# Two chained attention layers in 128 units: another order of the work behind the last unit's scores

**Profile.** The page is one execution under the profiler, slowest core; times in us unless marked ns, Lnnn a source line. Parts: engine busy times, 40 slices in busy tenths (PEclk is TensorE's granted clock), DMA queues, the critical chain, the costliest instruction groups (busy, mean ns, idle before and its releaser), DMA issues.

```text
span 2090.2 us, 104085 instructions
## 1 busy us (share of the span) xinstructions
PE 2017.1 (97%) x44544; PEld 1735.1 (83%) x44544; DVE 1570.1 (75%) x2002; ACT 1366.0 (65%) x1849; POOL 1442.9 (69%) x744
## 2 busy tenths in 40 slices
PE   6899999999999999999999999999999999999973
PEld 6778888888888888888888888888888888888862
DVE  4666877877877877877877877877777877777866
ACT  4555666666676666666666666666766766666653
POOL 4556677677676777677676676677677676677753
PEclk9999999999999999999999999999999999999986
DMA  3232333333333343333333333333333333333322
GB/s 114 66 93 70 100 93 93 108 113 95 105 113 96 105 113 98 103 113 99 102 113 102 99 113 104 96 113 105 96 113 107 97 110 112 89 113 114 97 72 106
DMA packets 246430, 212.31 MB, mean 102 GB/s; under 512 B 48768, under 2 KB 180352, under 8 KB 246400
## 3 DMA queue, kind: packets, MB, share of 16 engines
q1 hardware_dynamic: 246400, 211.88, 35.3%
HBM read 111.16 MB, written 33.55 MB: 69 GB/s over the span
## 4 chain that ended last, share of the span: by engine, by line
PE 81%; POOL 5%; DVE 5%; issue 5%; ACT 3%; POOLq 0%; DMA 0%; DVEq 0%; ACTq 0%; SPq 0%
PE scores L273 29%; PE proj L273 29%; PE scores L336 8%; PE att L379 8%; PE att L357 3%; PE proj L357 3%; DVE total L603 2%; POOL soft L763 2%; POOL res L780 1%; ACT soft L467 1%; POOL soft L757 1%; DVE stats L629 1%; POOL rstd L788 1%; ACT res L480 1%; DVE o_lo L578 1%
## 5 line engine op out<-in xcount | busy, mean ns | idle before, releaser
L757 POOL TENSOR_TENSOR soft<-soft,top 128x1024 f32<-128x1024 f32 x256 | 487.8, 1905 | 411.6 <-DVE top L599 411.6
L763 POOL TENSOR_TENSOR soft<-soft,inv_total 128x1024 f32<-128x1024 f32 x256 | 487.8, 1906 | 140.9 <-DVE inv_total L607 140.6
L591 DVE TENSOR_TENSOR soft<-scores,key_neg 128x1024 f32<-128x1024 f32 x256 | 312.3, 1220 | 192.0 <-PE scores L336 155.5
L603 DVE TENSOR_REDUCE total<-soft 128x16 f32<-128x1024 f32 x256 | 312.3, 1220 | 74.5 <-ACT soft L467 67.3
L273 PE MATMUL proj<-ctx_hi,w_in_lo 128*128 128x512 f32 x1024 | 340.8, 414 | 10.9 <-DVE w_in_lo L687 10.7
L463 ACT ACTIVATE softT<-att 128x1024 f32<-128x1024 f32 x128 | 131.1, 1025 | 296.8 <-PE att L357 296.8
L273 PE MATMUL proj<-ctx_hi,w_in_hi 128*128 128x512 f32 x1024 | 324.0, 398 | 0.0
L273 PE MATMUL proj<-ctx_lo,w_in_hi 128*128 128x512 f32 x1024 | 322.7, 396 | 0.0
L599 DVE TENSOR_REDUCE top<-soft 128x16 f32<-128x1024 f32 x256 | 312.4, 1220 | 8.8
L474 ACT ACTIVATE o_hi<-att,bias_in 128x512 fp32r<-128x512 f32 x256 | 162.0, 684 | 225.6 <-PE att L379 225.6
L467 ACT ACTIVATE soft<-soft 128x1024 f32<-128x1024 f32 x256 | 270.5, 1057 | 50.8 <-POOL soft L757 48.3
(11 more groups left out here) (47 smaller groups left out, 3436.4 us busy)
## 6 DMA issues: line engine op xcount, KB each, us to landing
v<-v_new SPq DMA_DIRECT2D x512, 128.0 KB, 2.5
ctx_raw<-ctx_dram SPq DMA_DIRECT2D x64, 512.0 KB, 5.6
mask<-mask_dram SPq DMA_DIRECT2D x128, 256.0 KB, 3.5
x_raw<-x_dram SPq DMA_DIRECT2D x64, 512.0 KB, 4.1
out_dram<-res SPq DMA_DIRECT2D x64, 512.0 KB, 2.7
key_mask<-mask_dram SPq DMA_DIRECT2D x128, 64.0 KB, 2.7
res<-w_in_t_dram SPq DMA_DIRECT2D x2, 768.0 KB, 5.8
res<-w_out_t_dram SPq DMA_DIRECT2D x2, 256.0 KB, 4.6
```

The costliest lines, as they stand in the source:

```text
L591: nc.vector.tensor_tensor(soft[l][:, hf].rearrange("p r c g k -> p r (c g k)"), scores[:, :, hf * cols:(hf + 1) * cols], key_neg[:, hf].re ...
L603: nc.vector.reduce_sum(total[:, l, hf, :], per_softmax(soft[l][:, hf]), AX.X).then_inc(totalled, 1)
L757: nc.gpsimd.tensor_tensor(per_softmax(soft[l][:, hf]), per_softmax(soft[l][:, hf]), top[:, l, hf, :].unsqueeze(2).to_broadcast([P, SOFTMAX ...
L763: nc.gpsimd.tensor_tensor(per_softmax(soft[l][:, hf]), per_softmax(soft[l][:, hf]), inv_total[:, l, hf, :].unsqueeze(2).to_broadcast([P, S ...
```

**Old kernel.**

| what | value |
|---|---|
| median of 3 runs | 2091.4 us (2090.69 to 2093.24) |
| profiled execution, its own time | 2092.29 us |
| its span in the profile | 2090.2 us |
| TensorE matmul busy | 2017.1 us (97%) |
| VectorE busy | 1570.1 us (75%) |
| GpSimd busy | 1442.9 us (69%) |
| ScalarE busy | 1366.0 us (65%) |
| chain that ended last, by engine | PE 81%, POOL 5%, DVE 5%, issue 5%, ACT 3% |
| end of the last matmul, from the timeline | 2064.3 us |

**Task.**

```python
def _chunk_attn(q, k, v, masks, W_in, b_in, W_out, b_out):   # q = k = v = ctx_4096
    ...
    scores = jnp.einsum('bnqhd,bnkhd->bnhqk', qh, kh) * scale
    scores = scores + jnp.where(km[:, :, None, None, :] > 0, 0.0, NEG)
    attn = jax.nn.softmax(scores, axis=-1)
    out = jnp.einsum('bnhqk,bnkhd->bnqhd', attn, vh).reshape(N, T, C)
    out = out @ W_out.T + b_out
    return out.transpose(0, 2, 1) * masks
...
out = _chunk_attn(q, k, v, masks, W_in, b_in, W_out, b_out) + x
mu = jnp.mean(out, axis=2, keepdims=True)
var = jnp.mean(jnp.square(out - mu), axis=2, keepdims=True)
return (out - mu) * jax.lax.rsqrt(var + EPS)
...
x = layer 0 of (x, ctx_4096, mask)
x = layer 1 of (x, ctx_4096, mask)
```

**Change tried.** TensorE attends units 125 and 126 one after the other, and then projects both. Unit 126's attended values are split into `ctx_hi` and `ctx_lo`, which no later projection reads, and its output goes to score banks 0 and 1 instead of 2 and 3. ScalarE's and VectorE's work behind the last scores is put in the matching order. The last addition of x moves from GpSimd to VectorE. Layers 0 and 1 are aggregated apart, each with its own inverse deviation; ScalarE normalises layer 0 of blocks 60 to 62 and VectorE that of block 63 alone. The last four stores are issued in another order. Inside the loops the instructions and their order stay; helper functions are only cut differently.

```diff
+        def attended(u):
+            return (ctx_hi, ctx_lo) if isinstance(u, int) and u == UNITS - 2 else (o_hi, o_lo)
+        def out_bank(u, m):
+            return scores[:, m if isinstance(u, int) and u == UNITS - 2 else 2 + m, :]
...
@@ sync @@
+                store_out(BLOCKS - NB // 2 + b, last_norm1_done, b + 1)
                 store_out(BLOCKS - NB + b, norm1_done, BLOCKS - NB + b + 1)
-                store_out(BLOCKS - NB // 2 + b, last_norm1_done, b + 1)
...
@@ tensor, fill_out @@
-                if exists(u + 2, UNITS):
-                    pe.wait_ge(masked, 2 * u + 6)
+                if exists(u + 1, UNITS):
+                    pe.wait_ge(masked, 2 * u + 6 if exists(u + 2, UNITS) else 2 * UNITS)
                 else:
                     pe.wait_ge(w_taken, 2 * u - 1 + m)
                 pe.wait_ge(o_lo_stored, 2 * u + 2)
-                passes(scores[:, 2 + m, :],
+                hi, lo = attended(u)
+                passes(out_bank(u, m),
...
@@ tensor, behind the loop @@
-            pe_block(BLOCKS - 1)
-            for l in range(LAYERS):
-                if l == 1:
-                    for hf in range(HALVES):
-                        transposes(UNITS - 1, 1, hf)
-                attend(UNITS - 2 + l, l)
+            i = BLOCKS - 1
+            pe_unit(i, 0)
+            for hf in range(HALVES):
+                transposes(UNITS - 2, 0, hf)
+            score(UNITS - 1)
+            for u in (UNITS - 3, UNITS - 2):
+                attend(u, u % 2)
+            for u in (UNITS - 3, UNITS - 2):
                 for m in range(KT):
-                    fill_out(UNITS - 2 + l, l, m)
+                    fill_out(u, u % 2, m)
+            for hf in range(HALVES):
+                transposes(UNITS - 1, 1, hf)
+            attend(UNITS - 1, 1)
+            for m in range(KT):
+                fill_out(UNITS - 1, 1, m)
...
@@ scalar, behind the loop @@
-            act_block(BLOCKS - 1, n, norm0=True, norm1=True)
+            i, u = BLOCKS - 1, UNITS - 1
+            act_unit(i, 0, n, norm0=True, norm1=True)
+            for hf in range(HALVES):
+                store_softT(u - 1, 0, hf)
+            store_o_hi(u - 2, 1)
+            normalise(0, i - 1 - LAG, n - 1, 0, norm0_done)
+            exponentials(u, 1, 0)
+            normalise(0, i - 1 - LAG, n - 1, 1, norm0_done)
+            normalise(1, i - RES_RING, n - 1, 0, norm1_done)
+            exponentials(u, 1, 1)
+            store_o_hi(u - 1, 0)
+            normalise(1, i - RES_RING, n - 1, 1, norm1_done)
             for m in range(KT):
-                normalise(1, BLOCKS - 1 - RES_RING, n - 1, m, norm1_done)
-                normalise(0, BLOCKS - 1 - LAG, n - 1, m, norm0_done)
-            store_o_hi(UNITS - 2, 0)
+                normalise(0, i - LAG, n - 1, m, norm0_done)
             for hf in range(HALVES):
-                store_softT(UNITS - 1, 1, hf)
-            store_o_hi(UNITS - 1, 1)
+                store_softT(u, 1, hf)
+            store_o_hi(u, 1)
+            for i in range(BLOCKS - NB, BLOCKS - 1):
+                for m in range(KT):
+                    normalise(0, i, n, m, norm0_done)
             for i in range(BLOCKS - 2 * NB, BLOCKS - NB):
                 for m in range(KT):
-                    normalise(1, i, n, m, norm1_done)
+                    normalise(1, i, n + 1, m, norm1_done)
...
@@ vector, behind the loop @@
-            dve_block(BLOCKS - 1, NB - 2, norm0=True, norm1=True)
+            last, u = BLOCKS - 1, UNITS - 1
+            dve_block(last, NB - 2, norm0=True, norm1=True, layers=[0])
+            for hf in range(HALVES):
+                mask_scores(u, 1, hf)
+                maxima(u, 1, hf)
             for g in range(KT):
-                store_o_lo(UNITS - 2, 0, g)
-            dve.wait_ge(res1_added, BLOCKS - LAG)
-            statistics(1, BLOCKS - 1 - LAG, NB - 1)
-            dve.wait_ge(x_added, BLOCKS - 1)
-            take_out(0, BLOCKS - 1)
+                store_o_lo(u - 2, 1, g)
+            for hf in range(HALVES):
+                sums(u, 1, hf)
+                invert(u, 1, hf)
             for g in range(KT):
-                store_o_lo(UNITS - 1, 1, g)
-            dve.wait_ge(x_added, BLOCKS)
-            statistics(0, BLOCKS - 1, NB - 1)
-            aggregate(n, [0, 1], (4 * n + 2) * NB)
-            for b in range(NB):
-                normalise(0, BLOCKS - NB + b, n, norm0_done)
-            take_out(1, BLOCKS - 1)
-            dve.wait_ge(norm0_done, BLOCKS)
+                store_o_lo(u - 1, 0, g)
+            dve.wait_ge(x_added, last)
+            statistics(0, last - 1, NB - 2)
+            dve.wait_ge(res1_added, last - ATT_RING)
+            take_out(1, last - 1)
+            take_out(0, last)
...
+            nc.vector.tensor_tensor(res[:, last % RES_RING], masked_out[:], x_raw[:], ALU.add).then_inc(last_x_added, 1)
+            dve.wait_ge(last_x_added, 1)
+            statistics(0, last, NB - 1)
+            aggregate(n, [0], 2 * BLOCKS + 2 * (BLOCKS - 2 - LAG))
+            dve.wait_ge(res1_added, last - LAG)
+            statistics(1, last - 1 - LAG, NB - 2)
+            for g in range(KT):
+                store_o_lo(u, 1, g)
+            normalise(0, last, n, last_norm0_done)
+            dve.wait_ge(res1_added, last - LAG + 1)
+            statistics(1, last - LAG, NB - 1)
+            aggregate(n + 1, [1], 2 * BLOCKS + 2 * (BLOCKS - LAG))
+            take_out(1, last)
+            dve.wait_ge(last_norm0_done, 1)
             dve.wait_ge(w_taken, 2 * UNITS)
...
             for b in range(NB - 1):
+                if b == 1:
+                    dve.wait_ge(last_res1_added, 1)
+                    statistics(1, last, NB - 1)
                 dve.wait_ge(res1_added, BLOCKS - NB + b + 1)
                 statistics(1, BLOCKS - NB + b, b)
-            dve.wait_ge(last_res1_added, 1)
-            statistics(1, BLOCKS - 1, NB - 1)
-            aggregate(BATCH, [1], 4 * BLOCKS)
+            aggregate(n + 2, [1], 4 * BLOCKS)
...
@@ gpsimd, behind the loop @@
             add_residual(BLOCKS - 1 - LAG)
-            add_x(BLOCKS - 1, recycled=True)
-            inverse_std(n, 0, 2)
-            with pool.Fori(BLOCKS - NB, BLOCKS - 1) as i:
+            inverse_std(n, 0, 1, BLOCKS - NB, 0)
+            inverse_std(n + 1, 1, 2, 0, BLOCKS - 2 * NB)
+            for i in range(BLOCKS - NB, BLOCKS - 1):
                 add_residual(i)
-            inverse_std(BATCH, 1, 2)
+            inverse_std(n + 2, 1, 2, 0, BLOCKS - NB)
```

More of the change, by code:

```diff
@@ L159, in build_attention @@
         stats_done, aggregated, var_ready = sem("stats_done"), sem("aggregated"), sem("var_ready")
+        last_x_added, last_norm0_done = sem("last_x_added"), sem("last_norm0_done")
         last_res1_added, last_norm1_done = sem("last_res1_added"), sem("last_norm1_done")
@@ L316, in fill_out @@
                 pe.wait_ge(o_lo_stored, 2 * u + 2)
-                passes(scores[:, 2 + m, :],
+                hi, lo = attended(u)
+                passes(out_bank(u, m),
                        [(w[:, k, m * P:(m + 1) * P], o[:, k, :]) for w, o in
-                        ((w_out_lo[l], o_hi), (w_out_hi[l], o_lo), (w_out_hi[l], o_hi)) for k in range(KT)],
+                        ((w_out_lo[l], hi), (w_out_hi[l], lo), (w_out_hi[l], hi)) for k in range(KT)],
                        w_filled)
@@ L382, in attend, with pe_unit @@
                 mm.then_inc(att_filled, 1)
+            def pe_unit(i, l):
+                u = 2 * i + l
+                if exists(u - 1, UNITS):
+                    for hf in range(HALVES):
+                        transposes(u - 1, 1 - l, hf)
+                score(u)
+                if exists(u - 2, UNITS):
+                    attend(u - 2, l)
+                if l == 1:
+                    pe.wait_ge(ctx_lo_ready, i + 2)
+                for m in range(KT):
+                    for bank in range(2):
+                        fill_qk(u + 1, 1 - l, m, bank)
+                for half in range(HALVES):
+                    fill_v(u + 1, 1 - l, half)
+                if exists(u - 2, UNITS):
+                    for m in range(KT):
+                        fill_out(u - 2, l, m)
             def pe_block(i):
                 for l in range(LAYERS):
-                    u = 2 * i + l
-                    if exists(u - 1, UNITS):
-                        for hf in range(HALVES):
[L389 to L393, removed]
-                        if l == 1:
[L396 to L404, removed]
+                    pe_unit(i, l)
             pe.wait_ge(w_lo_ready, 1)
@@ L419, in _ @@
                 pe_block(i)
-            pe_block(BLOCKS - 1)
-            for l in range(LAYERS):
-                if l == 1:
-                    for hf in range(HALVES):
-                        transposes(UNITS - 1, 1, hf)
-                attend(UNITS - 2 + l, l)
-                for m in range(KT):
-                    fill_out(UNITS - 2 + l, l, m)
+            i = BLOCKS - 1
```

(118 more changed lines are left out.)

1 line of the change is left out of this document (removed).

**Forecast.** No engine is full in the tail; its chain of waits bounds it, with GpSimd's additions bounding the normalisation. Gains of 4.7 and 6.7 us sum to 11.4, so 2091.4 becomes 2080.0 us, range 2074.5 to 2086.

**Outcome.** The kernel now needs 0.57% less time.

The changed kernel takes 2077.85 us (median of 6 runs, 2076.78 to 2080.76), the kernel before 2090.39 us (median of 6, 2087.76 to 2093.24) beside it. The ratio is 0.9943 with a 95% interval of 0.9932 to 0.9954, so the kernel is faster by 12.5 us at the medians, 0.57%.

The account below looks back on a forecast made before the run.

Parts of the forecast that it names:

- only the tail changes: Whole kernel: loops over the blocks unchanged, a difference only behind the last unit's scores, where the kernel before needs 61.8 us.
- The first term: Tail, attention chain: unit 126 attended right behind 125 with its own split buffers, projections back to back; 4.7 us gained.
- The 1.5 us taken back for a second stall: Tail, attention chain: 1.5 us deducted because attention behind scores had stalled 3.12 us and a second one now follows.
- the second term: Tail, unit 127's split values to last statistics: 21.1 us becomes 14.4, VectorE normalising one block; 6.7 us gained.
- the additions bound this part: Tail, normalisation: GpSimd's three additions of 2.34 us, 7.0 in all, set the time, standing behind the new aggregation.
- the 10.4 us behind the last statistics stay: End of the tail: the 10.4 us from the last statistics to the kernel's end stay unchanged.
- long straight-line code might stall the engines at six places: Tail chain: 3.12 us stalls at six places, 18.7 minus 11.4, give about 2098.7 us; slower kernel's chance 0.02.

**Why the prediction was right.**

The forecast was 2080.0 us within 2074.5 to 2086, and faster; 2077.85 us was measured. The change gains in the tail behind the last unit's scores alone, counted from their start: 63.4 us before and 48.5 after, 14.9 less. Two causes carry it. The other order of attention, split and projection, with unit 126's own buffers, VectorE's addition of x and the other order of the last stores, gives 7.8: with these alone the kernel took 2083.59 us beside 2091.61 before. The other 7.1 come from keeping VectorE's normalisation of layer 0 out of GpSimd's additions, which held it back. ScalarE's share, three of the four blocks, does most of it: it gives 5.7 us added alone to the kernel before (2085.42 us), and 6.4 behind the other order. Aggregating the layers apart then adds 0.7 (without it the changed kernel took 2077.05 us), but in a kernel in which VectorE normalises all four blocks it gives 4.5 by itself (tails of 55.6 and 51.1 us), and ScalarE's share then adds 2.5, which the medians don't show (2077.62 and 2077.85 us).

**That only the tail changes.** Right. The traces of the two kernels and of the five kernels with a part of the change start the last scores between 2024.45 and 2026.77 us, with no visible relation to the tail.

**The first term, 4.7 us for the attention chain.** The prediction put unit 126's attention into TensorE's idle time and let the two projections follow each other. That was right, the size too small. The last attention ended 21.7 instead of 29.8 us behind the start of the last scores, 8.1 us earlier, where 6.2 had been reconstructed and 4.7 was counted. The 8.1 us have three parts. The first projection starts 1.5 us earlier, with unit 126's attention already done: VectorE splits unit 125's values ahead of its sums and is ready after 8.4 instead of 11.9 us, a part of the new order that the prediction does not name and that no run tried alone. The 3.7 us between the two projections are gone. About 2.9 us are the clock: the 24 matmuls took 9.8 us before, in two pieces with TensorE idle ahead of each, the first at a granted clock of 0.51, and 6.9 us in one piece at 0.83.

The 1.5 us taken back for a second stall, like the 3.12 us inside unit 125's attention, were not needed: that stall stayed as it was (3.04 us), and unit 126's attention waited 2.31 us for VectorE's split of unit 125 instead. With the same buffers for both units, though, a stall of 2.15 us did turn up in the last attention, so the doubt was not empty. VectorE gave 1.6 of the 8.1 us back: it is at statistics when the last attention is ready, and the split values follow after 3.7 us, not 2.2. Counted to the split values, where the second term begins, the first term is 6.5 us.

**The second term, 6.7 us for the normalisation.** Right in its chain, off in one size. From the last split values to the last statistics it was 14.4 us in the sum and 13.2 in the trace, 21.1 before, so 7.9 us gained. VectorE's normalisation of one block had been put at a quarter of 9.89, 2.5 us; it takes 1.00. The 9.89 us for all four were not the cost of the eight instructions but of their place between GpSimd's additions: five took 0.53 to 0.55 us and three 2.57 to 2.60, each of the three starting just behind an addition. Left on VectorE with GpSimd idle, all eight take 3.73 us. The Trainium skill has this rule (SBUF — State Buffer, section "Who interferes with whom"): VectorE in its two-port mode and GpSimd exclude each other for a whole instruction; a VectorE instruction with two inputs from SBUF collides with GpSimd's reads. This trace agrees: three of eight instructions end 0.3 us behind the end of the addition (2.34 to 2.35 us long) that had begun just before them. In which mode an instruction ran, no row says. The aggregation and inverse deviation took 1.8 instead of 2.3 us, and GpSimd's three additions 7.97 instead of 7.0, with VectorE's own addition of 1.23 us among them.

**That the additions bound this part.** Right: VectorE waits 0.98 us for the last of them before the last statistics. They are also why aggregating apart is worth so little: layer 1's aggregation stands ahead of them on GpSimd, and layer 0's own aggregation makes the last split 0.8 us later, so the additions start only 0.7 us earlier than behind a joint one. With VectorE normalising all four blocks, the same aggregation is what keeps the additions off it.

**That the 10.4 us behind the last statistics stay.** Nearly: 9.9 us. The changed kernel and the four others with its order of the last stores show 9.8 to 9.9, the two with the old one 10.4. The order of the stores is the likely reason; it wasn't tried alone.

**That long straight-line code might stall the engines at six places, the way to a slower kernel.** It didn't. In the last block and the tail, TensorE's pauses for nothing that the trace shows are 2.16, 1.73 and 3.04 us, against 1.59, 1.90 and 3.12 before. A fourth, 1.57 us before the last attention in both, carries the same mark in the trace, but ends 0.1 us behind ScalarE's copy of the last probabilities.

The two terms in the trace are 6.5 and 7.9 us and the stores' 0.5, 14.9 us in all, against 11.4 forecast and 12.5 measured at the medians. So both terms were short, and the sum stands nearer to the medians than to the trace: the profiled execution of the kernel before was 1.9 us over its median and that of the changed kernel 1.1 under. Executions of the kernel before scatter over 5.5 us (2087.76 to 2093.24), so that the medians gave 12.5 and not 14.9 is probably scatter, and that the forecast came so near to them is in part luck.

**What to carry to other kernels.**

In the tail of a pipelined kernel, lay out each engine's queue as it stands and put ready work into the waits of the engine that the others follow. Here one attention moved ahead of one projection, with buffers that nobody used any more, closed 3.7 us and kept the clock up for another 2.9, and a split moved ahead of a sum made room for it.

Before a long run of VectorE instructions is taken at its mean, look at the shortest and the longest. Here a median of 0.54 us with a maximum of 2.6 us meant that some were held behind GpSimd, and the cure was another engine or another time, not less work.

A run with one part undone shows what the part adds to the others, not what it is worth by itself. Undoing the separate aggregation cost 0.7 us with ScalarE's share in place and 4.5 us without it. Where two parts may cure the same wait, measure all four combinations.

**What the runs showed of the hardware.**

- GpSimd and VectorE held each other back in both directions. VectorE's addition of two float32 tiles (128x1024) takes 1.23 us where it doesn't wait, and 2.09 to 2.98 us where one of GpSimd's additions was already running. GpSimd's three additions of 2.35 us took 7.95 to 8.01 us, not 7.05 (three times 2.35), in all five kernels in which they ran back to back and one VectorE addition fell among them, whichever of the two had waited.
- VectorE's statistics (0.68 us each) did not change beside GpSimd's additions: they took 669 to 694 ns over all of the changed kernel's tail and that of the kernel in which VectorE normalises all four blocks.
- GpSimd's addition also held a VectorE instruction with one input, the normalisation (128x512, float32): 0.54 us where GpSimd is idle, 2.57 to 2.60 us where one of GpSimd's additions had begun just before.
- After 2.3 to 2.4 us of idle time TensorE's clock is not the same everywhere. In the kernel before, idle for 2.31 us behind unit 126's attention, it went from 1.00 to 0.50, and the next pairs of matmuls took 1.05 us; in the changed kernel with the same buffers for units 125 and 126, idle for 2.38 us behind unit 125's projection, it stayed at 1.00, and the next pairs took 0.70 and 0.62 us.
- TensorE stalled for 2.85 to 3.04 us in the middle of unit 125's attention in all kernels shown (3.12 before), always after its first 27 recorded matmuls, at a place written out behind the loop. Between 160 and 1990 us, in the loop, no attention has such a gap in any of the traces; ahead of that there are some (2.12, 1.85 and 3.84 us in the kernel before, all before 113 us). The DMA view has a hint: the queue named instruction moves 22 packets of 16 KB in each kernel (`q8 instruction: 22, 0.36, 0.1%`), none between 160 and 1990 us, and one of them falls into this stall in all seven (at 2029.4 us in the kernel before, stall from 2028.7 to 2031.8). Other packets of the queue have no pause beside them. So instructions that come late are the likely reason; no run tries it.
